# A graph layer on one core: the gathers of GpSimd tied to TensorE's slots, a pair of them per slot

## The edit

GpSimd gets one more wait before each even gather `j` of every step but step 0. The wait is for `z_ps` to reach (c-1)*9 + j/2 + 5, which is the end of the edge MLP in slot j/2 + 4 of TensorE's step c-1 (counted on into step c from slot 9 on). So the two gathers of pair 0 of step c may start after slot 4 of step c-1, those of pair 5 after slot 0 of step c and those of pair 8 after slot 3 of step c. The other waits stay, and no transfer changes.

```diff
                     for j in fetched(c, i):
+                        if j % 2 == 0 and c > 0:
+                            pool.wait_ge(z_ps, (c - 1) * U + (j // 2 + 5))
                         nc.gpsimd.indirect_dma_start(
                             out=edge_rows[:, u, j, 0:ROW], out_offset=None, in_=table,
```

## What the kernel has to compute

```python
h = relu(layernorm(x))
edge_weight = (deg[src] * deg[dst]) ** -0.5
edge_msg = relu(edge_attr @ W1e + b1e) @ W2e + b2e          # 206250 x 64 -> 128
messages = (h[src] + edge_msg) * edge_weight[:, None]
agg = segment_sum(messages, dst, num_segments=6250)
hid = relu(((1 + gin_eps) * h + agg) @ W1n + b1n) @ W2n + b2n
out = hid + h
out = out * rsqrt(mean(out * out) + eps) * rms_w
return x + out
```

## Baseline

| | before |
|---|---|
| median of the runs | 1179.64 us |
| the profiled execution's own time | 1179.02 us |
| span of its records | 1177.3 us |
| TensorE (PE) busy | 1046.9 us, 89% |
| VectorE (DVE) busy | 945.4 us, 80% |
| GpSimd (POOL) busy | 824.6 us, 70% |
| ScalarE (ACT) busy | 719.9 us, 61% |
| DMA, mean | 123 GB/s |
| TensorE's granted clock, mean | 0.988 of full speed |

### Profiler output for the unedited kernel

How to read it: one execution, slowest core, us unless ns; L and a number is a source line. 1 busy time by engine, 2 the same in 40 slices (tenths; PEclk the granted TensorE clock), 3 DMA queues, 4 the chain that set the end, 5 groups by cost and what they waited for, 6 DMA issues and landing times. The chain is left out here.

```text
span 1177.3 us, 34585 instructions
## 1 busy us (share of the span) xinstructions
PE 1046.9 (89%) x12030; PEld 751.6 (64%) x12030; DVE 945.4 (80%) x4416; ACT 719.9 (61%) x1295; POOL 824.6 (70%) x846
## 2 busy tenths in 40 slices
PE   0325999999999999999999999999999999999865
PEld 0323677777777776667766676666776677666643
DVE  7799888888888788788778878877887787787458
ACT  6853666666666666556556666655665566666335
POOL 1047777777777777777777777777777777777455
PEclk9999999999999999999999999999999999999978
DMA  6045544444543443353344345334434533442183
GB/s 216 1 154 156 140 109 125 130 118 105 141 118 105 113 147 104 104 154 107 104 130 129 106 105 154 105 104 121 140 105 106 151 105 104 137 123 69 51 336 103
DMA packets 67529, 145.16 MB, mean 123 GB/s; under 512 B 24275, under 2 KB 25862, under 8 KB 67232
## 3 DMA queue, kind: packets, MB, share of 16 engines
q1 hardware_dynamic: 40688, 86.72, 22.6%
q0 software_dynamic: 25664, 53.02, 19.2%
q10 hardware_dynamic: 1008, 3.21, 0.8%
HBM read 136.31 MB, written 6.57 MB: 121 GB/s over the span
## 5 line engine op out<-in xcount | busy, mean ns | idle before, releaser
L976 POOL DMA_INDIRECT arena<-node_rows,idx x802 | 780.9, 974 | 248.3 <-issue 242.8
L1136 ACT ACTIVATE arena<-bank 128x686 f16<-128x686 f32 x405 | 367.7, 908 | 232.8 <-PE bank L1046 231.2
L1128 ACT ACTIVATE arena<-bank 128x512 f32<-128x512 f32 (+1 forms) x450 | 244.9, 555 | 155.1 <-PE bank L1001 139.2
L1057 PE MATMUL bank<-t_words,arena 128*126 128x256 f16 x2205 | 297.3, 276 | 0.8 <-ACT arena L1136 0.4
L1202 DVE SCALAR_TENSOR_TENSOR arena<-iota_h,hi_f,bank 128x98 f32<-128x98 f32 x810 | 220.8, 308 | 36.5 <-PE bank L1011 34.5
L1001 PE MATMUL bank<-w1e,arena 64*128 64x128 f32 x3240 | 249.1, 274 | 0.0
L1057 PEld LDWEIGHTS bank<-t_words,arena 128*126 128x126 f16 x2205 | 234.0, 137 | 3.3 <-issue 1.0
L1186 DVE TENSOR_SCALAR arena<-iota_c,code 128x343 f16<-128x343 f16 x810 | 232.5, 329 | 2.3 <-PE bank L1046 2.0
L1001 PEld LDWEIGHTS bank<-w1e,arena 64*128 64x128 f32 x3240 | 218.3, 191 | 0.0
L1046 PE MATMUL bank<-arena 128*128 128x343 f16 x810 | 186.7, 312 | 0.8 <-ACT arena L1136 0.6
L1011 PE MATMUL bank<-s_parts,arena 128*128 128x98 f16 x810 | 105.8, 213 | 54.8 <-DVE arena L1202 29.9
(11 more groups left out here) (196 smaller groups left out, 857.0 us busy)
## 6 DMA issues: line engine op xcount, KB each, us to landing
arena<-in_attr SPq DMA_DIRECT2D x135, 384.0 KB
arena<-low_src SPq DMA_DIRECT2D x47, 288.0 KB, 3.5
arena<-node_rows,idx POOLq DMA_INDIRECT x802
node_rows<-arena SPq DMA_DIRECT2D x1, 3160.5 KB, 8.9
arena<-in_x ACTq DMA_DIRECT2D x7, 448.0 KB, 10.8
arena<-node_rows SPq DMA_DIRECT2D x6, 516.0 KB, 10.8
t_words<-s_kp SPq DMA_DIRECT2D x6, 512.0 KB, 10.0
arena<-in_x SPq DMA_DIRECT2D x6, 512.0 KB, 12.7
```

The costliest lines, as they stand in the source:

```text
L976: nc.gpsimd.indirect_dma_start(out=edge_rows[:, u, j, 0:ROW], out_offset=None, in_=table, in_offset=bass.IndirectOffsetOnAxis(ap=idx[:, u, ...
L1057: mm = nc.tensor.matmul(x_sum[0:XC, 0:2 * D], strip[:, u, k, :], T16[:, k, :], start=k == 0, stop=k == NBLK - 1)
L1128: ins = nc.scalar.activation(out.rearrange("p (j o) d -> p o j d", o=2), of, ACT.Relu)
L1136: nc.scalar.activation(strip[:, u, :, 2 * p * W:2 * p * W + 2 * W].rearrange("p k (t w) -> p t k w", t=2), pair_bank[:, :].rearrange("p (t ...
```

## Measured

Run time stayed within half a per cent, up by 0.34%.

The changed kernel takes 1184.02 us (median of 11 runs, 1183.12 to 1184.37) against 1179.7 us of the kernel before (median of 11, 1178.12 to 1183.05). The ratio is 1.0034, with a 95% interval of 1.0025 to 1.0043: 4.3 us slower. The profiled execution took 1182.96 us, its span is 1181.2 us.

What follows compares the result with a forecast made beforehand. The prediction took GpSimd's unbroken chain of gathers to bound the edge pass, so a delayed start is added to the end: 1179.6 + 3.9 = 1183.5 us, range 1181.5 to 1187.5.

Steps and rivals of the forecast that it cites:

- GpSimd sets the pace: Edge pass: gathers run unbroken at 1.273 us each, 22.9 us per step, against TensorE's 21.8 us while rows are there.
- satisfied waits are free: GpSimd's gaps at unit borders, which have a satisfied wait, are 0.30 us as well; unhidden 10 ns waits would add 4 us.
- The size: Step 1's first gather waits for slot 4 of step 0 and starts 3.8 us late; 3.9 us added to the time.
- thin margins: Step 2's first gather at about 129.4 us, its gate at about 128.5; margins then grow; 0 to 1 us more lost.
- the forecast of no loss there: First gathers of steps 2 and 3: gates pass at about 128.5 and 150.2 us, gathers due about 129.4 and 152.
- The way to the other side: First waits move gathers from a crowded stretch (up to 1.17 us, not 0.94), ending at 1180.5 us; same 0.12, faster 0.06.

## Review

### Why the prediction was right

**The cause of the 4.3 us is one stall.** GpSimd's 802 gathers, about 1.27 us from one to the next, are a chain without a break that sets the end of the edge pass. The new wait before the first gather of step 1 (gather 19) breaks it once, for 4.47 us in place of an issue gap of 0.30 us, and the end comes 4.3 us later (1179.7 to 1184.02 us). With the new waits kept in step 1 alone the kernel took 1183.99 us, kept in all later steps alone 1180.45 us, beside 1180.04 us without any on the same chip. With the stall lengthened to 10.36 us the kernel took 1190.09 us, 10.05 us over the kernel before.

**That GpSimd sets the pace was right.** The profile's page gives it 70% busy and TensorE 89%, which looks like the reverse. But the page does not count the issue gaps: 0.974 us busy and 0.30 us idle per gather are 22.9 us per step, and TensorE needs 21.68. The second sign is VectorE's 100.8 us of waiting for gathers. With two of 18 gathers per step left out and every matmul kept, the kernel took 1147.3 us beside about 1181.

**That satisfied waits are free was right, though one row given for it shows nothing.** The prediction pointed to the gap of 0.30 us at 125.59 us as one with a wait in it; that gather is in step 1, whose gathers had no wait. The first gather of step 2, which has one, starts at 130.75 us, and its gap is 0.30 us too. Idle time before gathers was 248.3 us in total with 383 more waits and 248.3 us without them. The hardware view of this is in the Trainium skill, "DMA: Bandwidth & Descriptors", section "Anatomy of one DMA": a semaphore wait happens on the issuing sequencer before dispatch, and not in the DMA engines. The trace agrees: a wait that binds shows as a gap before the gather on GpSimd (4.47 us), and the gathers behind it follow at 0.30 us again.

**The size.** The prediction worked out a start 3.8 us late and added 3.9 us; the time grew by 4.3. It let the MLP of slot 4, which the gather waits for, end at 110.8 us and the gather start 0.3 us later, at 111.1. The 0.3 us was right (0.29 us in the traces), but the MLP ended at 111.38 us. Of these 0.6 us, 0.26 were there from the start of the pass, for the gathers as well, and so lengthen no stall. The rest comes from slot 2, whose MLP took 1.06 us, where in the trace before it took 0.66. That MLP differs from run to run: with the wait of step 1 put four slots later it took 0.61.

**One term rested on a miscount.** The prediction, and the caption of the GpSimd rows before it, took the gather at 125.59 us for the 37th, the first of step 2. It is the 33rd; the 37th starts at 130.75 us. So the "thin margins" of about 1 us at step 2, for which up to 1 us more was allowed, were not thin. In the trace after, the gate of gather 37 (the MLP that its new wait names) passed at 129.47 us and the gather started at 134.54. By the MLP ends in that trace GpSimd comes to its gates 5 us after they pass in step 2, 15 us in step 10 and about 20 us from step 14 on, when VectorE has begun to wait for gathers and TensorE falls into GpSimd's step. The error made the range wider on the slow side than the rows call for; the forecast of no loss there stood.

**The way to the other side** was that gathers moved out of the crowded start would run quicker and give the delay back. At most a small part of it is there: from gather 19 to gather 37 it was 23.50 us before and 22.87 us after, 0.6 of the 4.2 us, but 23.25 with the waits of step 1 alone and 23.15 with the stall of 10.36 us. So it did not grow with the stall. From gather 37 to the last it was 973.0 us before and 973.4 after, which takes 0.4 back again.

### What to carry to other kernels

Find the engine whose chain has no break, gaps of issue included, and not the one with the highest busy share: a start that is put off there is paid in full at the end, however early in the kernel and however far ahead of its consumer it seems. Spacing out an engine's work costs nothing only while that engine has slack, and the lead it builds in the first steps may be the slack that the whole pass lives on. A wait that is already passed is free here, so gates may be put in densely as long as none of them binds. And count the rows before you name one: the index of one gather was off by four here.

### What the runs showed of the hardware

An indirect gather of 128 rows (516 bytes each) holds GpSimd for 0.94 us at best and 1.70 us in the crowded start (page mean 974 ns), and between two there are 0.30 us in every trace where nothing holds it back, with satisfied waits in the gap or without. The Trainium skill, "DMA: Bandwidth & Descriptors", section "SWDGE vs HWDGE vs iDMA", says that GpSimd's own cores compute the descriptors of the DMAs issued from it. The trace agrees in that each gather is 0.94 us or more of GpSimd's time. A gather takes 1.0 to 1.1 us now and then. In the one long execution that was traced the mean was 977 against 974 ns, 2.4 us over 802 gathers (783.3 against 780.9 us), which is most of the 3.2 us by which that execution (1182.25 us) was longer than the one traced before (1179.02). What lengthens a gather was not tried.

TensorE's step, where nothing holds it up, was 21.68 us in four traces and about 21.77 us in three. The longer one has 2.61 instead of 2.53 us in slot 1 and comes with a pair of VectorE compares of 0.62 to 0.64 instead of 0.53 us. With fewer gathers the kernel took 1147.3 us without the new waits, at 21.68, and 1150.46 us with them, at 21.77; I had expected no difference. The new waits hold GpSimd in every step from 7 on there, but the longer step occurs also where no wait holds it, so they are not shown to be the cause. The mechanism is open.
